# Cross attention of a decoder layer: maxima and subtraction over two banks in one instruction

### Which function is being tuned?

```python
qh = jnp.einsum('bcn,oc->bon', q, Wq).reshape(b, HEADS, DIM_HEAD, -1)
kh = jnp.einsum('bcn,oc->bon', k, Wk).reshape(b, HEADS, DIM_HEAD, -1)
vh = jnp.einsum('bcn,oc->bon', v, Wv).reshape(b, HEADS, DIM_HEAD, -1)
qh = jax.nn.softmax(qh, axis=-2) * SCALE          # SCALE = 64 ** -0.5
kh = jax.nn.softmax(kh, axis=-1)
context = jnp.einsum('bhdn,bhen->bhde', kh, vh)
out = jnp.einsum('bhde,bhdn->bhen', context, qh).reshape(b, HIDDEN, -1)
out = jnp.einsum('bcn,oc->bon', out, Wo) + bo[None, :, None]
```

### What was edited?

The two KB banks become one PSUM tile of 2 x 512 columns, and the two QB banks another. Matmuls and the exponentials of k still address one bank each. VectorE takes the maximum of k over both banks with one instruction (two results per row) and negates both with another; for q it takes the head maxima of two tiles and subtracts them with one instruction each. So it waits for two projections at a time, and the semaphores of the negated maxima and of the freed q banks count halves of an element instead of tiles. The factor 64^-0.5, by which the reciprocal sums of k were multiplied for every element, is put into U when it is copied, once.

```diff
--- before.py
+++ after.py
@@ -948,8 +948,9 @@
         root = ek[:, 0, 0:2, :]
         scaled = ek[:, 0, 2:4, :]
 
-        KB = [ps(f"x_KB{i}", [P, DM]) for i in range(2)]
-        QB = [ps(f"x_QB{i}", [P, DM]) for i in range(2)]
+        KBS, QBS = ps("x_KB", [P, 2, DM]), ps("x_QB", [P, 2, DM])
+        KB = [KBS[:, i] for i in range(2)]
+        QB = [QBS[:, i] for i in range(2)]
         TB = [ps(f"x_TB{i}", [P, 4, P]) for i in range(2)]
         GB = ps("x_GB", [P, DM])
         YB = ps("x_YB", [P, DM])
@@ -1018,13 +1019,13 @@
                     copy(row(XS[c, bass.ds(2 * t + r, 1), :]), xn[c, :]).then_inc(s["xs_hi"], 1)
 
             def k_exp(n, par, j):
-                act.wait_ge(s["kneg_ready"], n * JT + j + 1)
+                act.wait_ge(s["kneg_ready"], n * 2 + j // 2 + 1)
                 nc.scalar.activation(ek[:, par, j, :], KB[j % 2][:, :], ACT.Exp, scale=1 / WS,
                                      bias=knmax[:, par, j:j + 1],
                                      accum_out=ksum[:, par, j:j + 1]).then_inc(s["k_free"], 1)
 
             def q_exp(n, par, half):
-                act.wait_ge(s["q_free"], n * NN + 2 * half + 2 + 2)
+                act.wait_ge(s["q_free"], n * 2 + half + 1 + 1)
                 c = slice(2 * half, 2 * half + 2)
                 nc.scalar.activation(qs[:, par, c, :], qs[:, par, c, :], ACT.Exp, scale=1 / WS)\
                     .then_inc(s["q_exp"], 1)
@@ -1049,7 +1050,7 @@
             for half in range(2):
                 q_exp(0, 0, half)
             act.wait_ge(s["u_full"], 1)
-            copy(U[:, :], GB[:, :]).then_inc(s["u_ready"], 1)
+            copy(U[:, :], GB[:, :], XD ** -0.5).then_inc(s["u_ready"], 1)
             context_high(2)
             context_high(3)
 
@@ -1130,7 +1131,7 @@
         @block.vector
         def _(dve):
             own = Chain(dve, s["own"])
-            dve.sem_inc(s["q_free"], 2)
+            dve.sem_inc(s["q_free"], 1)
             dve.sem_inc(s["y_free"], 1)
             dve.sem_inc(s["mt_ready"], 1)
             dve.sem_inc(s["bc_free"], 2)
@@ -1151,19 +1152,22 @@
                                             row(XS[a, bass.ds(2 * t + r, 1), :]), ALU.subtract).then_inc(s["xs_lo"], 1)
 
 
-            def k_max(n, par, j):
-
-                dve.wait_ge(s["k_full"], n * JT + j + 1)
-                own.link(nc.vector.tensor_reduce(kmax[:, par, j:j + 1], KB[j % 2][:, :], AX.X, ALU.max))
-                nc.vector.tensor_scalar(knmax[:, par, j:j + 1], kmax[:, par, j:j + 1], -1 / WS, None,
+            def k_max(n, par, half):
+
+                dve.wait_ge(s["k_full"], n * JT + 2 * half + 2)
+                c = slice(2 * half, 2 * half + 2)
+                own.link(nc.vector.tensor_reduce(kmax[:, par, c], KBS[:, :, :], AX.X, ALU.max))
+                nc.vector.tensor_scalar(knmax[:, par, c], kmax[:, par, c], -1 / WS, None,
                                         ALU.mult).then_inc(s["kneg_ready"], 1)
 
-            def q_shift(n, par, i):
-                dve.wait_ge(s["q_full"], n * NN + i + 1)
-                v3 = QB[i % 2][:, :].rearrange("p (h d) -> p h d", d=XD)
-                own.link(nc.vector.tensor_reduce(qmax[:, i, :], v3, AX.X, ALU.max))
-                nc.vector.tensor_tensor(qs[:, par, i, :].rearrange("p (h d) -> p h d", d=XD), v3,
-                                        qmax[:, i, :].unsqueeze(2).to_broadcast([P, XH, XD]),
+            def q_shift(n, par, half):
+                dve.wait_ge(s["q_full"], n * NN + 2 * half + 2)
+                c = slice(2 * half, 2 * half + 2)
+                v3 = QBS[:, :, :].rearrange("p i (h d) -> p (i h) d", d=XD)
+                m2 = qmax[:, c, :].rearrange("p i h -> p (i h)")
+                own.link(nc.vector.tensor_reduce(m2, v3, AX.X, ALU.max))
+                nc.vector.tensor_tensor(qs[:, par, c, :].rearrange("p i (h d) -> p (i h) d", d=XD), v3,
+                                        m2.unsqueeze(2).to_broadcast([P, 2 * XH, XD]),
                                         ALU.subtract).then_inc(s["q_free"], 1)
 
             def q_sum(n, par, half):
@@ -1182,22 +1186,19 @@
                 own.mark(layernorm_tile(nc, X, st, t))
             layernorm_finish(own, nc, st, mv, rs).then_inc(s["var_ready"], 1)
             k_max(0, 0, 0)
-            k_max(0, 0, 1)
             dve.wait_ge(s["root_ready"], 1)
             own.link(nc.vector.reciprocal(rs[:, :], rs[:, :]))
             normed(0)
-            k_max(0, 0, 2)
-            k_max(0, 0, 3)
+            k_max(0, 0, 1)
             x_low(0)
             dve.wait_ge(s["small_loaded"], 64)
 
             own.link(nc.vector.tensor_scalar(g8[:, :], g_raw[:, :], float(np.sqrt(CH)), None, ALU.mult))
-            for i in range(NN):
-                q_shift(0, 0, i)
-                if i % 2:
-                    q_sum(0, 0, i // 2)
+            for half in range(2):
+                q_shift(0, 0, half)
+                q_sum(0, 0, half)
             PRO = own.n
-            BODY = 2 * (JT + NN + 2) + 2 * 2
+            BODY = 2 * (2 + 2 + 2) + 2
 
             def read_y(it):
                 dve.wait_ge(s["y_full"], it + 1)
@@ -1217,17 +1218,13 @@
                     more = not (last and par == 1)
                     if more:
                         k_max(n + 1, 1 - par, 0)
-                        k_max(n + 1, 1 - par, 1)
                         q_shift(n + 1, 1 - par, 0)
-                        q_shift(n + 1, 1 - par, 1)
                     if par == 0 and not last:
                         normed(it + 1)
                     if more:
-                        k_max(n + 1, 1 - par, 2)
-                        k_max(n + 1, 1 - par, 3)
+                        k_max(n + 1, 1 - par, 1)
                         q_sum(n + 1, 1 - par, 0)
-                        q_shift(n + 1, 1 - par, 2)
-                        q_shift(n + 1, 1 - par, 3)
+                        q_shift(n + 1, 1 - par, 1)
                     if par == 0 and not first:
                         read_y(it - 1)
                     if par == 0 and not last:
@@ -1237,7 +1234,6 @@
 
                     dve.wait_ge(s["k_free"], n * JT + JT + 2)
                     own.link(nc.vector.reciprocal(krec[:, :], ksum[:, par, :]))
-                    own.link(nc.vector.tensor_scalar(krec[:, :], krec[:, :], XD ** -0.5, None, ALU.mult))
                     dve.wait_ge(s["m_full"], n + 1)
                     for r in range(2):
                         c = slice(64 * r, 64 * r + 64)
@@ -1284,7 +1280,7 @@
             def q_proj(n, i):
                 if i == 0:
                     pe.wait_ge(s["xs_lo"], n + 1)
-                pe.wait_ge(s["q_free"], n * NN + i + 1)
+                pe.wait_ge(s["q_free"], n * 2 + i // 2 + 1)
                 stat = XS[:, bass.ds(n, 1), i * P:(i + 1) * P].rearrange("p o n -> p (o n)")
                 for a in range(2):
                     ins = nc.tensor.matmul(QB[i % 2][:, :], stat, w16[:, 0, a, :], start=(a == 0), stop=(a == 1))
@@ -1362,7 +1358,7 @@
 
                         pe.wait_ge(s["const2"], 16)
                         pe.wait_ge(s["k_free"], BATCH * JT + 2)
-                        pe.wait_ge(s["q_free"], BATCH * NN + 2)
+                        pe.wait_ge(s["q_free"], BATCH * 2 + 1)
                         for t in range(4):
                             squares(t)
                     if first and par == 0:
```

### What did one profiled run look like?

One profiled execution on the slowest core, in us unless ns is written; L12 is line 12 of the kernel. 1 busy time (PEld: TensorE's weight loads), 2 busy tenths in 40 slices (PEclk: granted clock), 3 DMA queues, 4 the chain that ended last, 5 costly groups with the idle time before them and its releaser, 6 DMA issues. The chain is left out here.

```text
span 1692.9 us, 33379 instructions
## 1 busy us (share of the span) xinstructions
PE 1476.2 (87%) x13796; PEld 906.3 (54%) x13796; DVE 1279.1 (76%) x1845; ACT 837.1 (49%) x1348; POOL 432.7 (26%) x325
## 2 busy tenths in 40 slices
PE   5878899999999999999999995768889878998476
PEld 3556557566566566566565662334444444665233
DVE  5687977787787787787787773288999874776996
ACT  3574564554655655656556442067767732221221
POOL 2031340340340340331332234044344200211000
PEclk9998999999999999999999997979999978999689
DMA  5111211211220220220211100110111010000000
GB/s 173 45 35 41 95 44 39 90 51 30 90 67 16 90 67 15 86 64 15 95 49 37 54 23 21 55 31 23 47 45 46 14 67 7 0 0 1 7 19 25
DMA packets 79887, 77.04 MB, mean 46 GB/s; under 512 B 15696, under 2 KB 61520, under 8 KB 79760
## 3 DMA queue, kind: packets, MB, share of 16 engines
q1 hardware_dynamic: 70944, 52.46, 10.3%
q0 software_dynamic: 8672, 22.56, 4.2%
q10 hardware_dynamic: 144, 0.16, 0.0%
HBM read 64.61 MB, written 10.55 MB: 44 GB/s over the span
## 5 line engine op out<-in xcount | busy, mean ns | idle before, releaser
L721 PE MATMUL OB<-o,aT 128*128 128x512 f16 x1536 | 343.7, 385 | 2.1 <-DVE o L531 2.1
L721 PEld LDWEIGHTS OB<-o,aT 128*128 128x128 f16 x1536 | 152.4, 99 | 190.2 <-issue 12.2
L721 PE MATMUL PJ<-w,XT 128*128 128x128 f16 x3072 | 188.6, 223 | 6.2 <-ACT lk_swap L391 6.2
L721 PEld LDWEIGHTS PJ<-w,XT 128*128 128x128 f16 x3072 | 183.4, 100 | 15.6 <-ACT lk_swap L391 8.7
L721 PE MATMUL PJ<-XT,w 128*128 128x512 f16 x768 | 171.5, 379 | 5.0 <-DVE lv L531 4.3
L391 ACT ACTIVATE lv<-PJ 128x512 f16<-128x512 f32 x64 | 38.1, 596 | 276.9 <-PE PJ L721 276.9
L375 POOL TENSOR_TENSOR unit_in<-unit_in,u_rec 128x1024 f32<-128x1024 f32 (+2 forms) x19 | 32.0, 1688 | 452.6 <-ACT unit_in L391 452.6
L721 PEld LDWEIGHTS PJ<-XT,w 128*128 128x128 f16 x768 | 73.4, 98 | 89.5 <-issue 6.1
L1102 POOL TENSOR_TENSOR x_qs<-x_qs,x_qsum 128x1024 f32<-128x1024 f32 x32 | 60.9, 1902 | 140.8 <-DVE x_qsum L1175 140.8
L665 DVE TENSOR_REDUCE k_raw<-s_sb 128x16 f32<-128x1024 f32 x32 | 39.0, 1220 | 75.4 <-ACT s_sb L491 75.4
L1899 PE MATMUL f_YB<-wd_ffn,f_hT 128*128 128x512 f16 (+1 forms) x264 | 68.7, 426 | 21.4 <-DVE f_hT L1789 21.4
(11 more groups left out here) (237 smaller groups left out, 3171.4 us busy)
## 6 DMA issues: line engine op xcount, KB each, us to landing
w_raw<-w_q SPq DMA_DIRECT2D x32, 256.0 KB, 2.7
w_raw<-w_lv SPq DMA_DIRECT2D x32, 256.0 KB, 3.7
o_raw<-w_o SPq DMA_DIRECT2D x8, 1024.0 KB, 5.9
o_raw<-w_lo SPq DMA_DIRECT2D x8, 1024.0 KB, 10.1
scratch<-unit POOLq DMA_DIRECT2D x20, 256.0 KB, 3.0
p_down<-scratch_d SPq DMA_DIRECT2D x4, 688.0 KB, 7.3
X<-x SPq DMA_DIRECT2D x8, 256.0 KB, 5.7
kv_raw<-w_k SPq DMA_DIRECT2D x8, 256.0 KB, 4.3
```

The costliest lines, as they stand in the source:

```text
L721: last = nc.tensor.matmul(out, lhs(a), rhs(b), start=(n == 0), stop=(n == 3 * len(pairs) - 1))
```

### How fast was the old version?

| | us |
|---|---|
| time, median of 3 runs (lowest, highest) | 1697.48 (1693.89, 1703.9) |
| the profiled execution: its time, its span | 1694.64, 1692.9 |
| VectorE busy in the span | 1279.1 |
| TensorE busy in the span | 1476.2 |
| cross attention, steady stretch 1150 to 1330: VectorE, TensorE, ScalarE, GpSimd busy | 164.16, 154.73, 124.65, 70.48 |

### What did the forecast say?

The prediction took the ring of VectorE, ScalarE and TensorE, not VectorE alone, to set the pace. Gains of about 0.25 and 0.17 us about cancelled the lateness, leaving a turn at 28.7 us: 1697 us, range 1688 to 1706.

### What happened to the run time?

About level: a run takes 0.32% more time than it did.

The changed kernel takes 1700.97 us (median of 20 runs, 1698.44 to 1706.8) against 1696.72 us for the kernel before in the same rounds: ratio 1.0032, 95% interval 1.0019 to 1.0045. It is slower, by 4.3 us by the medians; the ratio makes it 5.4 us.

A forecast was written before the change was run, and what follows sets the result against it.

The forecast's parts named there:

- The price of one wide instruction: VectorE in cross attention: a maximum or subtraction over 1024 columns priced at 1.22 us, against 0.67 to 0.69 us over 512.
- The sum of the savings: VectorE per batch element: wider maxima and subtractions, two negations and one scaling save 1.3 us, 21 us in 16 elements.
- ceiling: The 21 us saved on VectorE is the most the kernel could gain, if VectorE alone set the pace.
- two negations of 0.15 us: Term of VectorE's saving per batch element: two short negations of k's maxima disappear, 0.15 us each.
- the prediction had 0.53: First k exponential of a half on ScalarE waits for the maximum of both banks and starts 0.53 us later.
- The ring: Each half of k: maximum on VectorE, exponential on ScalarE freeing the bank, next k projection on TensorE, next maximum.
- about 1 us was forecast: VectorE reaches the second double maximum some 0.5 us earlier and idles about 1 us there, in both parities.
- The forecast's main rival: Delays add up round the ring of engines, 0.8 us in a turn, 1704 us; slower had chance 0.28.
- one turn at the full clock, 28.7 us: Cross attention loop: a turn of two elements was worked out at 28.7 us, as before the change.
- the gains and the lateness balanced: VectorE's gains, about 0.25 us in the shifts and 0.17 us in the scaling, about equal its lateness.

### Why was the prediction wrong?

The main cause of the slowdown: the change put two negated maxima into one VectorE instruction of two columns, and such an instruction waits while GpSimd multiplies in SBUF, where the old one of one column did not. This wait is called the hold below. The instruction took 0.56 to 0.89 us in place of 0.15 us in all 15 places where GpSimd's multiplication was running, and 0.17 us elsewhere. With the two negations put back into instructions of one column and all else left changed, the time fell from 1700.97 to 1695.47 us, to that of the kernel before (ratio 1.0000, interval 0.9979 to 1.0021); with nothing but the second column added to the old kernel, it rose by 12.8 us, from 1696.97 to 1709.73 us.

The forecast was 1697 us, no change. The time lies inside its range of 1688 to 1706 us, but the kernel is slower by more than the measurement leaves open. Point by point:

- The price of one wide instruction, 1.22 us for 1024 columns against two of 0.67 to 0.69 us, was right: the wide maxima and subtractions took 1.19 to 1.22 us. The sum of the savings, 21 us of VectorE's work in 16 elements, was not: VectorE's busy time fell by 9.6 us, about 1.1 us in a turn of two elements. That the saving is only a ceiling was right: the turn does not shrink with it.
- The step that failed is the term "two negations of 0.15 us": it counted the merged negation as one more short instruction and so as 4.8 us saved in 16 elements. In the trace all negations together took about 9.8 us before and 13.2 us after. A merged one cost 0.17 us with GpSimd idle and up to 0.89 us beside it, and it sits at the worst place, right ahead of the exponential that ScalarE is waiting for. From the start of the maximum to the start of that exponential it was 0.91 us before and 2.00 us after. Of the 1.09 us the prediction had 0.53; with the negations apart the distance was 1.45 us, so 0.54 us is the double maximum and 0.55 us the hold.
- The ring, by which the later exponential delays TensorE's next k projection and then VectorE's next maximum, was right. TensorE's wait went from 1.91 to 2.71 us, and VectorE then sat idle 0.79 to 1.20 us before the second double maximum of one element and about 0.6 us in the other, where about 1 us was forecast. The forecast's main rival was that the delays add up to 0.8 us in a turn, 1704 us in all. At equal clock the turn did grow by 0.8 to 1.0 us, but the greater part of that is the hold, which the rival did not have.
- The clock was left out. The prediction took one turn at the full clock, 28.7 us, as the pattern, though in the kernel before others ran partly at 1.2 GHz, TensorE's lower level, with a mean granted clock of 0.94 in a turn of 29.7 to 30.0 us. After the change every steady turn had 0.94 or less. At 0.94 a turn was 29.9 to 30.3 us with the negations apart and 30.7 to 30.8 us with the hold. So the hold itself is worth about 0.6 us in a turn, an estimate of near 5 us in eight; how much of the rest is the lost turns at the full clock was not isolated. With the negations apart one turn of the five read had the full clock and took the forecast 28.7 us.
- Taken apart step by step, by the medians: the doubled q and the factor in U about -5 us (with k put back as before the kernel took 1692.02 us; interval of the ratio 0.9955 to 0.9999), the double maximum of k about +3.5, the hold +5.5; by the ratios -3.9, +3.9 and +5.4. The steps add up to the measured loss by construction, so the sum checks nothing. In the one profiled execution of each, the stretch from the first k projection to the last negation gives the same signs with other sizes: -1.1, +4.9 and +6.5 us. So the hold is the largest cost in all three countings. Without it the gains and the lateness balanced in the timed runs (ratio 1.0000), as forecast, while in the profiled execution the stretch was still 3.8 us longer; how large each of the two is stays open.

The trace of the kernel before held the warning, and its price too: GpSimd's multiplication ran from 1199.04 to 1200.94 us, the first negation started at 1199.72 us, and a scaling of four columns on VectorE, 0.17 us elsewhere, took 0.81 and 0.60 us in the two places where it began while GpSimd was subtracting in SBUF. The Trainium skill, page SBUF — State Buffer, section "Who interferes with whom", says that VectorE and GpSimd share a pair of SBUF ports, which is taken exclusively for a whole instruction by whoever issues first, and that tensor_scalar is among the operations that can use it. The Trainium skill, page VectorE: DVE Perf Modes, section "What auto-detection actually checks", gives the condition: one source and the destination in SBUF, with the outermost dimension that is not 1 even or equal on both sides. The traces agree: over the traces of all five kernels a negation of one column never waited for GpSimd (93 that began beside its multiplication or subtraction), one of two columns always did (33), and the end came 0.02 to 0.03 us after GpSimd's in the changed kernel. That the port pair is what the negation waits for is the page's account; the runs show the wait and its end.

### What carries over to other kernels?

Before merging small VectorE instructions, look at what GpSimd does at that moment: an instruction of one column that slips past it can become one that is held until it is done, and the wait stands in the trace as duration, not as idle time. Look for one instruction with two durations, and add start and duration to see whose end it shares. And where a ring of engines sets the pace, merging costs on the side whose first result another engine is waiting for (here k, some 3.5 us without the hold) and can pay on the side whose result is needed late (here q, where the gain is only just clear of the noise).

### What did the runs show of the hardware?

- A multiplication of two fp32 values per partition, by a constant, SBUF to SBUF, took 0.17 us alone and up to 1.43 us beside a GpSimd multiplication of 1.90 us; on one value per partition it took 0.15 us in both cases. The maximum from PSUM (1.22 us) and the negation of one column ran beside the same GpSimd instruction without any delay.
- The multiplication of two values was not held by all work of GpSimd: beside its issue of an indirect DMA it took 0.17 us in 11 of 11 places.
- VectorE's maximum and subtraction over two PSUM banks in one instruction took 1.22 us against 2 x 0.69 us: 0.16 us saved. The sum over 1024 columns of SBUF takes the same 1.22 us, so crossing from one bank to the next showed no extra cost.
